# Rotated cross queries, a context norm that shares the first root chain, and split first transfers in a two-block cross-attention transformer kernel

### What does this kernel compute?

```python
# block L0 (rope in both attentions), H=16 heads of DH=64, D=128, context 32 x 96 per batch
attn_in  = adaln(x, cond, ln1, g1, b1)
x        = attn(attn_in, attn_in, sa_wq, sa_wkv, sa_wo, sa_bo) + x
cross_in = adaln(x, cond, ln1, g1, b1)
ctx_n    = ln(context, ca_lnc_w, ca_lnc_b)
x        = attn(cross_in, ctx_n, ca_wq, ca_wkv, ca_wo, ca_bo) + x
h        = gelu(adaln(x, cond, ln2, g2, b2) @ ff_w1 + ff_b1, approximate=False)
x        = h @ ff_w2 + ff_b2 + x

def rope(x, sin, cos):              # on q and k of every head
    xe, xo = x[..., ::2], x[..., 1::2]
    return stack((xe*cos - xo*sin, xe*sin + xo*cos), -1).reshape(x.shape)
# attn(xq, ctx): softmax(rope(q) @ rope(k).T * DH**-0.5) @ v @ wo + bo

# block L1 (no rope): self-attention, cross-attention with the raw context, gated GELU feed-forward
```

### Which lines change?

- Context norm: its statistics become a fifth column of the arrays of the first norm, so that one root chain serves both; the three steps that make `ctx_n` move from place 201 of the order to place 65. The context is loaded second; its scale and shift get a semaphore of their own.
- Cross queries: for ten of the sixteen (chunk, pair) steps, VectorE swaps neighbours (`rsh`) instead of a copy or a sine product, GpSimd multiplies by the sines and adds to the cosine product (`rsum`), and the scores are one product instead of two.
- Transfers: block 0's conditioning weights come in two halves, each with its own products (`ada`, `ada2`); SyncE waits for the first half before it issues weight chunks 3, 4 and 5 (5 was ScalarE's), and for the rope tables before it issues the rest.
- `warm` steps: 39 instead of 35; ten instead of nine at the start, two new ones at 622 and 626 after block 0's self-attention, and 25 instead of 24 behind block 1's.
- A new table of start numbers for all steps. Of it the diff below shows the lines of the steps named here.

```diff
--- before.py
+++ after.py
-CHAIN = 10
 THIRD_ORDER = 0.375
 SINE_POOL = (0, 2, 4, 6)
+ROPED = tuple((0, p) for p in range(PAIRS)) + ((1, 0), (1, 4))
 PJ_SLOTS = 4
...
+def sine_by(c, p):
+
+    return "roped" if (c, p) in ROPED else "pool" if p in SINE_POOL else "vector"
...
-WARMS = 35
+WARMS = 39
 
 
 STARTS = {
-    "warm": (14, 17, 18, 20, 22, 23, 26, 28, 30, 782, 784, 1063, 1065, 1067, 1069, 1071, 1073, 1077, 1079, 1083,
-        1085, 1087, 1089, 1092, 1095, 1097, 1098, 1107, 1110, 1111, 1113, 1115, 1117, 1121, 1123),
...
-    "ada": (9, 253),
...
-    "vec2": (27,),
-    "ctxn": (201,),
...
+    "warm": (11, 13, 18, 20, 21, 22, 24, 25, 28, 31, 622, 626, 790, 792, 1071, 1073, 1075, 1077, 1079, 1081,
+        1085, 1087, 1091, 1093, 1095, 1097, 1100, 1103, 1105, 1106, 1115, 1118, 1119, 1121, 1123, 1125,
+        1129, 1131, 1139),
...
+    "ada": (8, 533),
...
+    "ada2": (48,),
+    "vec2": (53,),
+    "ctxn": (65,),
...
-    "cq": (553, 604, 606, 593, 598, 619, 624, 628, 641, 642, 644, 653, 659, 664, 672, 679),
...
-    "cs": (590, 612, 617, 621, 625, 633, 640, 647, 655, 661, 667, 674, 681, 685, 688, 693, 1082),
...
+    "cq": (590, 594, 602, 591, 608, 620, 633, 639, 647, 648, 654, 661, 667, 673, 679, 687),
...
+    "rsh": (595, 601, 610, 600, 613, 623, 636, 643, 652, 674),
+    "rsum": (598, 611, 624, 603, 617, 629, 644, 650, 657, 677),
+    "cs": (604, 618, 630, 632, 637, 640, 651, 658, 665, 670, 675, 681, 689, 693, 697, 701, 1090),
...
...
 
@@ -675,19 +687,24 @@
             x_rows, out_rows = (x.rearrange("(t p) d -> p t d", p=P) for x in (x_in, x_out))
 
             sp.dma_start(x_sb[:, 0:GT, :], x_rows[:, 0:GT, :]).then_inc(x_loaded[0], 16)
+            sp.dma_start(ctx_sb[:, :], ctx_in).then_inc(ctx_loaded, 16)
             sp.dma_start(condT[:, :], cond_in).then_inc(cond_loaded, 16)
             sp.dma_start(cols[0][:, :], colp[0]).then_inc(cond_loaded, 16)
-            sp.dma_start(raw_cols[:, RAW_ADA[0] * N:RAW_ADA[0] * N + 4 * D], w128[0][:, columns_of(0, "ada")]
-                         ).then_inc(ada_in[0], 16)
-            sp.dma_start(rope_cs[:, :], tables).then_inc(rope_in, 16)
-            for c in (3, 4):
-                sp.dma_start(source(c), w128[0][:, chunk_columns(c)]).then_inc(w_in[c], 16)
+            ada_cols = columns_of(0, "ada").start
+            for m in range(2):
+                sp.dma_start(raw_cols[:, RAW_ADA[0] * N + 2 * m * D:RAW_ADA[0] * N + 2 * (m + 1) * D],
+                             w128[0][:, ada_cols + 2 * m * D:ada_cols + 2 * (m + 1) * D]).then_inc(ada_in[2 * m], 16)
+                if m == 0:
+                    sp.dma_start(rope_cs[:, :], tables).then_inc(rope_in, 16)
+                    sp.wait_ge(ada_in[0], 16)
+                    for c in (3, 4, 5):
+                        sp.dma_start(source(c), w128[0][:, chunk_columns(c)]).then_inc(w_in[c], 16)
+                    sp.wait_ge(rope_in, 16)
             for li in range(LAYERS):
                 sp.dma_start(bias_rows[li][:, :, :].rearrange("p a d -> p (a d)"),
                              rowp[li][0:1, 0:3 * D].broadcast_to([P, 3 * D])).then_inc(rows_in, 16)
             sp.dma_start(cols[1][:, :], colp[1]).then_inc(rows_in, 16)
-            sp.dma_start(ctx_sb[:, :], ctx_in).then_inc(ctx_loaded, 16)
-            sp.dma_start(lnc[:, :], rowp[0][0:1, 3 * D:3 * D + 2 * CD].broadcast_to([J, 2 * CD])).then_inc(ctx_loaded, 16)
+            sp.dma_start(lnc[:, :], rowp[0][0:1, 3 * D:3 * D + 2 * CD].broadcast_to([J, 2 * CD])).then_inc(lnc_loaded, 16)
             sp.dma_start(raw_cols[:, RAW_ADA[1] * N:RAW_ADA[1] * N + 6 * D], w128[1][:, columns_of(1, "ada")]
                          ).then_inc(ada_in[1], 16)
...
 
+            def cross_rope(c, p):
+                tile, swapped = cq_cos[:, p % CQ_RING, :], cq_sin[:, p % CQ_RING, :]
+                pool.wait_ge(S["cq_swapped"], at("cq_swapped", "rsh", c, p))
+                pool.wait_ge(S["cq_cos"], at("cq_cos", "ra", c, p))
+                pool.tensor_tensor(swapped, swapped, sin[:, c * W:c * W + W], ALU.mult).then_inc(S["cq_turned"], 1)
+                pool.wait_ge(S["cq_turned"], at("cq_turned", "rsum", c, p))
+                pool.tensor_tensor(tile, tile, swapped, ALU.add).then_inc(S["cq_roped"], 1)
...
-            def conditions(li):
-                pe.wait_ge(ada_in[li], 16)
-                if li == 0:
-                    pe.wait_ge(cond_loaded, 16 * 2)
-                claim("ada", li)
-                for m in range(6 if li else 4):
+            def conditions(li, second=False):
+                step = ("ada2",) if second else ("ada", li)
+                pe.wait_ge(ada_in[2 if second else li], 16)
+                pe.wait_ge(cond_loaded, 16 * 2)
+                claim(*step)
+                for m in range(6) if li else (2, 3) if second else (0, 1):
                     at_col = RAW_ADA[li] * N + m * D
-                    ins = pe.matmul(pj("ada", li)[:, m:m + 1], raw_cols[:, at_col:at_col + D], condT[:, :],
+                    ins = pe.matmul(pj(*step)[:, m:m + 1], raw_cols[:, at_col:at_col + D], condT[:, :],
                                     start=True, stop=True)
                 ins.then_inc(S["pj_full"], 1)
...
                     cs = slice(p * 2 * J, (p + 1) * 2 * J)
+                    roped = sine_by(c, p) == "roped"
                     for t in range(GT):
                         ts = slice(t * P, t * P + P)
-                        pe.matmul(out[:, t, cs], cq_cos[:, p % CQ_RING, ts], k_diag[:, p, :], start=True, stop=False)
-                        ins = pe.matmul(out[:, t, cs], cq_sin[:, p % CQ_RING, ts], k_diag_s[:, p, :], start=False,
-                                        stop=True)
+                        ins = pe.matmul(out[:, t, cs], cq_cos[:, p % CQ_RING, ts], k_diag[:, p, :], start=True,
+                                        stop=roped)
+                        if not roped:
+                            ins = pe.matmul(out[:, t, cs], cq_sin[:, p % CQ_RING, ts], k_diag_s[:, p, :], start=False,
+                                            stop=True)
                 ins.then_inc(S["cs_full"], 1)
...
-            for c in (0, 1, 2, 5):
+            for c in (0, 1, 2):
                 act.dma_start(source(c), w128[0][:, chunk_columns(c)]).then_inc(w_in[c], 16)
...
         def _(dve):
+            dve.memset(mv[:, N // P, :], 0.0)
+
             def modulate_first(m):
 
                 if m:
+                    dve.wait_ge(S["pj_full"], at("pj_full", "ada2"))
                     dve.wait_ge(S["vecs_made"], at("vecs_made", "vecs", 0))
-                a, col, vec = pj("ada", 0), cols[0], vecs[0]
+                a, col, vec = pj("ada2") if m else pj("ada", 0), cols[0], vecs[0]
                 n = (0, 2)[m]
...
 
             def norm_context():
-                half_v, sq_v, y, var = (ctx_root[:, i:i + 1] for i in range(4))
-                dve.wait_ge(ctx_loaded, 16 * 2)
-                dve.bn_stats(ctx_stats[:, :], ctx_sb[:, :]).then_inc(ctx_step, 1)
+                at_row = N // P
+                dve.wait_ge(S["chain"], at("chain", "root", 0, 0, 0, 2))
+                dve.wait_ge(lnc_loaded, 16)
+                dve.tensor_scalar(ctx_n[:, :], ctx_sb[:, :], mv[0:J, at_row, 0:1], rstd[0:J, at_row:at_row + 1], ALU.subtract,
+                                  ALU.mult).then_inc(ctx_step, 1)
                 dve.wait_ge(ctx_step, 1)
-                dve.bn_aggr(ctx_mv[:, :], ctx_stats[:, :]).then_inc(ctx_step, 1)
-                root_start(dve, ctx_mv[:, 1:2], var, half_v, y, ctx_step, 2)
-                root_newton(dve, half_v, sq_v, y, ctx_step, 4)
-                root_third_order(dve, var, sq_v, y, ctx_step, 7)
-                dve.wait_ge(ctx_step, CHAIN + 1)
-                dve.tensor_scalar(ctx_n[:, :], ctx_sb[:, :], ctx_mv[:, 0:1], y, ALU.subtract, ALU.mult).then_inc(ctx_step, 1)
-                dve.wait_ge(ctx_step, CHAIN + 2)
                 dve.tensor_tensor(ctx_n[:, :], ctx_n[:, :], lnc[:, 0:CD], ALU.mult).then_inc(ctx_step, 1)
-                dve.wait_ge(ctx_step, CHAIN + 3)
+                dve.wait_ge(ctx_step, 2)
                 dve.tensor_tensor(ctx_n[:, :], ctx_n[:, :], lnc[:, CD:2 * CD], ALU.add).then_inc(S["ctx_ready"], 1)
...
-
+                if (li, n, c) == (0, 0, 1):
+                    dve.wait_ge(ctx_loaded, 16)
+                    dve.bn_stats(ctx_stats[:, :], ctx_sb[:, :])
                 dve.drain()
+                if (li, n, c) == (0, 0, 1):
+                    dve.bn_aggr(mv[0:J, N // P, :], ctx_stats[:, :])
                 for t in range(c * GT, c * GT + GT):
                     ins = dve.bn_aggr(mv[:, t, :], stats[:, t, :])
                 ins.then_inc(S["chain"], 1)
...
             def root(li, n, c, part):
-                ts = slice(c * GT, (c + groups(li, n) if (li, n) == (0, 0) else c + 1) * GT)
...
+
+            def cross_swap(c, p):
+                dve.wait_ge(S["pj_full"], at("pj_full", "cq", c, p))
+                k = c * PAIRS + p - CQ_RING
```

(138 more changed lines are left out.)

30 lines of the change are left out of this document (17 added, 13 removed), and 39 rows, old and new, of the table STARTS.

### Where does the old version spend its time?

How to read it: one execution, slowest core, us unless ns; L and a number is a source line. 1 busy time by engine, 2 the same in 40 slices (tenths; PEclk the granted TensorE clock), 3 DMA queues, 4 the chain that set the end, 5 groups by cost and what they waited for, 6 DMA issues and landing times.

```text
span 321.5 us, 6196 instructions; the slowest of 8 cores (306.2 to 321.5 us)
## 1 busy us (share of the span) xinstructions
PE 283.4 (88%) x2068; PEld 219.7 (68%) x2068; DVE 192.7 (60%) x491; ACT 188.0 (58%) x460; POOL 80.4 (25%) x95
## 2 busy tenths in 40 slices
PE   0597889799999999899899969898999999997775
PEld 0574656469685766568599958796866666676675
DVE  3679866986655867462163984458845465225552
ACT  2234998667887879887101422563899798800222
POOL 2047888767463215300011200010000000000000
PEclk9999999979999999999965995899999999999899
DMA  6995112002211001010110062001000100100000
GB/s 123 273 208 157 42 43 84 18 17 50 64 40 51 17 20 40 31 29 4 35 66 0 3 169 61 0 3 33 2 1 19 33 17 20 35 17 2 0 0 16
DMA packets 10926, 14.81 MB, mean 46 GB/s; under 512 B 1936, under 2 KB 7184, under 8 KB 10896
## 3 DMA queue, kind: packets, MB, share of 16 engines
q1 hardware_dynamic: 10048, 13.25, 15.5%
q10 hardware_dynamic: 848, 1.18, 1.7%
HBM read 14.24 MB, written 0.18 MB: 45 GB/s over the span
## 4 chain that ended last, share of the span: by engine, by line
PE 66%; DVE 14%; issue 7%; DMA 5%; ACT 5%; POOL 3%; SPq 1%; DVEq 0%; ACTq 0%
PE pj_bank L991 12%; PE pj_bank L1014 12%; PE s_pair L981 10%; PE pj_bank L839 4%; PE pj_bank L1026 4%; DMA raw<-w 3%; PE pj_bank L1072 3%; PE pj_bank L840 3%; PE pj_bank L841 3%; PE s_pair L1053 2%; PE pj_bank L847 2%; PE pj_bank L1083 2%; PE pj_bank L876 2%; PE s_pair L1052 2%; PE pj_bank L895 2%
## 5 line engine op out<-in xcount | busy, mean ns | idle before, releaser
L1485 DVE TENSOR_REDUCE negmax<-s_pair 128x2 f32<-128x1024 f32 x48 | 58.4, 1220 | 29.3 <-PE s_pair L981 29.1
L1248 ACT ACTIVATE probs<-s_pair,negmax 128x512 f32<-128x512 f32 x96 | 65.4, 686 | 5.7 <-DVE negmax L1485 4.7
L1258 ACT COPY pT<-pj_bank 128x512 f32<-128x512 f32 x96 | 52.8, 587 | 15.4 <-PE pj_bank L991 15.0
L991 PE MATMUL pj_bank<-ident,probs 128*128 128x128 f32 x384 | 54.3, 280 | 1.0 <-DVE oT L1512 1.0
L991 PEld LDWEIGHTS pj_bank<-ident,probs 128*128 128x128 f32 x384 | 41.7, 141 | 16.6 <-issue 11.8
L1014 PE MATMUL pj_bank<-pT,v_sb 128*64 128x256 f32 x384 | 46.7, 385 | 0.2 <-ACT v_sb L1226 0.2
L1014 PEld LDWEIGHTS pj_bank<-pT,v_sb 128*64 128x64 f32 x384 | 25.6, 136 | 16.1 <-issue 3.7
L981 PE MATMUL s_pair<-k_hi,q_hi 64*128 64x512 f32 x96 | 23.9, 494 | 1.0 <-DVE k_lo L1481 1.0
L784 POOL TENSOR_TENSOR x_own<-x_own,bias_rows 128x256 f32<-128x256 f32 x2 | 1.5, 728 | 92.4 <-DVE h_f L1448 92.4
L790 POOL TENSOR_TENSOR rot_q<-rot_q,rope_cs 128x256 f32<-128x256 f32 x16 | 13.3, 830 | 41.1 <-DVE rot_q L1476 41.1
L1219 ACT CAST h_hi<-h_f 128x256 fp32r<-128x256 f32 x10 | 4.1, 406 | 31.9 <-DVE h_f L1456 31.8
(11 more groups left out here) (197 smaller groups left out, 594.5 us busy)
## 6 DMA issues: line engine op xcount, KB each, us to landing
r_sb<-r_s SPq DMA_DIRECT2D x48, 64.0 KB, 2.6
stage<-w SPq DMA_DIRECT2D x11, 256.0 KB, 2.8
raw<-w SPq DMA_DIRECT2D x3, 384.0 KB, 13.7
raw<-w ACTq DMA_DIRECT2D x4, 256.0 KB, 8.8
wo<-wo SPq DMA_DIRECT2D x2, 512.0 KB, 9.1
raw<-w SPq DMA_DIRECT2D x3, 256.0 KB, 9.8
rope_cs<-tables SPq DMA_DIRECT2D x1, 544.0 KB, 10.6
f<-f SPq DMA_DIRECT2D x2, 256.0 KB, 9.1
```

The lines of the kernel that those rows point to most:

```text
L991: ins = pe.transpose(pj("t", u, head, kk)[:, at_col:at_col + P], probs[:, u % 2, t, head, kt * P:(kt + 1) * P], ident[:, :])
L1248: act.activation(probs[:, u % 2, t, head, :], scores("sm", u, t)[:, head, :], ACT.Exp, bias=negmax[:, u % 2, t, head:head + 1], accum_out= ...
L1258: act.copy(pT[:, u % 2, head, 2 * kk:2 * kk + 2, :], pj("t", u, head, kk).rearrange("p (k q) -> p k q", q=W)).then_inc(S["pt_act"], 1)
L1485: dve.tensor_reduce(negmax[:, u % 2, t, :], scores("sm", u, t)[:, :, :], AX_X, ALU.max, negate=True).then_inc(S["max_made"], 1)
```

### How long did it take before?

| what | value |
|---|---|
| spans of the eight cores | 306.2 to 321.5 us |
| mean granted TensorE clock of the cores | 0.952 (the slowest core) to 0.993 (the 306.2 us core) |
| PE busy | 283.4 us, 88% |
| DVE busy | 192.7 us, 60% |
| ACT busy | 188.0 us, 58% |
| POOL busy | 80.4 us, 25% |
| chain that ended last | PE 66%, DVE 14%, issue 7%, DMA 5%, ACT 5%, POOL 3% |

### What happened to the run time?

Change in run time: +1.9%.

The changed kernel took 327.57 us (median of 14 runs; lowest 325.47), the kernel before 325.63 us (median of 14 beside it; its first three had a median of 322.53). The ratio is 1.019, 95% interval 1.014 to 1.025: slower by 1.9%.

What follows compares the result with a forecast made beforehand. TensorE, 88% busy, was taken to bound the kernel. 322.5 - 2 (start) - 4 (context norm) + 1 (its moved steps) - 3 (cross-attention) + 0.5 (fillers) = 315, put at 315.5 us; range 309.5 to 321.5 us.

Steps and rivals of the forecast that it cites:

- The cross-attention: Block 0's cross-attention: 40 sine products fewer give 5 us, GpSimd's two passes a pair cost some back, 3 us gain kept.
- The strongest other way that it named: Context's scale lands late, VectorE waits at the start, GpSimd's pairs starve TensorE in cross-attention, clock falls as before: 324 us.
- The context norm: At 58 to 64 us: sharing the root removes most of TensorE's idle and clock loss, 4 us; three moved steps cost 1.
- The start: Kernel's start: with half the conditioning weights to wait for, projections begin 2 to 3 us earlier; 2 us gain passed on.
- The slowest core: Slowest of eight cores sets the time; clock falls differ between them, so some gain may not reach it: 315.5, not 315.

### Why was the prediction wrong?

The forecast was 315.5 us, in a range of 309.5 to 321.5, faster by over 2% at even odds, from 322.5 us for the kernel before. The kernel became 1.9% slower: 327.57 us, against 325.63 for the kernel before beside it. Below, the median core is the median over all cores of all runs of a kernel: 315.9 us before, 321.9 after.

**The main cause.** The ten rotated cross queries took 40 sine products off TensorE in block 0's cross-attention, and gave GpSimd 20 passes of 0.73 us for those pairs instead of six. Those products had helped to keep TensorE full while VectorE normed the second chunk. Without them TensorE was 4.34 us busy of the 7 us from 162 us on, on the slowest core, at full clock (6.82 us before, on the core that kept full clock there); then its clock fell, at 168 to 172 us on seven of the eight cores, from 2.4 to 1.2 GHz, and on four cores of the profiled run it stayed there for 34 to 38 us on end, on a fifth for 27; before, no piece was longer than 13.7 us. With the rotation alone undone in the changed kernel, the median core took 316.5 us instead of 321.9, and the kernel 323.23. With the rotation alone put into the kernel before, the median core went from 315.9 to 322.1 us. With six fillers more in the same stretch of the changed kernel the median core was at 316.6 us; with each rotated product issued twice, at 316.6 too (beside 315.5 for the kernel before on that chip). All four agree on 5 to 6 us, and the last two, in which GpSimd kept all its passes, point to the clock as the way. In whole times, the changed kernel took 324.07 us with the fillers and 325.01 us with the products issued twice. Of these two only the fillers' ratio to the kernel before, 0.983 to 1.002, lies clear of the changed kernel's 1.014 to 1.025.

**The cross-attention (forecast: 40 products less give 5 us, GpSimd takes 2 back, 3 us gained).** This is the step that failed, in sign: about 5.4 us lost (321.9 - 316.5). The forecast took the price of the products, 10.8 us for 42 of them, halved for overlap, from the slowest core, where the clock stood at 0.66 between 160 and 180 us; the other seven cores had the full clock there. At full clock the products were worth nothing: from the start of the first to that of the last score product it took 23.2 us on the one core of the changed kernel that kept the full clock, and 22.3 to 22.7 us on all cores with the rotation undone, though TensorE had 40 products more to do. The forecast saw GpSimd's two passes a pair, but did not ask what TensorE would do in the time given back, which was, on the slowest core, to stand idle for 1.6 us for the second chunk's norm, 1.1 us for GpSimd and 0.9 us for the low part of h. It also took VectorE's swap to stand for a copy of VectorE's own; for six of the ten pairs the copy was ScalarE's, and VectorE, which makes that norm, got six passes of 0.44 us more. Where the clock fell on top, the matmuls that followed cost more: the same stretch took 29.6 to 30.6 us on five cores. The strongest other way that it named had this mechanism (pairs starve TensorE, the clock falls), but "as before", at 324 us, and tied to a late scale of the context that did not come: it was priced as one short fall and not as a long one.

**The context norm (forecast: 4 us gained, 1 given back).** Right in kind. The wait of 2.45 us is gone, TensorE is busy for 19.38 us of the 20 from 60 us on instead of 17.55 on every core, and the clock there went from 0.91 to 1.00 on the slowest one. With the shared root alone in the kernel before, the median core was 2.5 us faster, less than the 4 us and within what its single runs scatter; by the slowest core that run was inconclusive (0.981 to 1.008). The context's scale was not late: VectorE went from the step before straight into the norm. But the three steps took 0.85, 0.70 and 0.78 us in the busy start, 2.3 us, in front of the keys' low part that the first scores wait for.

**The start (forecast: 2 us gained).** Wrong. The low part of h was ready 1.6 us earlier, but 32 fillers, 4.76 us, held TensorE until 17.87 us and let only part of that through, and the first scores started 1.6 us later on the slowest core, at 29.71 us for 28.09. The new order puts products of the value weights ahead of the queries', so VectorE waited 3.4 to 4.5 us for its first query projection on the eight cores (2.1 to 3.5 before), and the three steps of the context's norm then stand ahead of the keys' low part. Between 20 and 60 us TensorE was busy for 31.1 to 32.5 us on the cores, for 34.0 to 35.0 us before. These rows put the loss into the order of the steps behind the transfers; that order was not tried alone. With the rotation undone, the changed kernel's median core is at 316.5 us, 0.6 us behind the kernel before: of the 5 us that the forecast expected from start and norm together, none can be seen. Worked out from these medians, of the median core's 6.0 us in all the rotation is 5.4 and the shared root -2.5; what is left, 3.1 us, is an estimate for the new order, the start and the transfers together, and they were not tried one by one.

**The slowest core.** The forecast said that some of the gain may not reach it. It is worse than that: by the slowest core alone none of the five kernels built to take the change apart can be told from the kernel before (every interval holds 1), though their median cores differ from it by 0.6 to 6.2 us.

**The clock that stayed low.** On the slowest core TensorE was 24.32 us busy of the 25 us from 180 us on, and the clock was 0.50 all through:

```profile
180.00:205.00 25.00, 24.32 (x121) 23.01 (x121) 13.34 (x37) 5.47 (x10) 1.45 (x2) 0.50 0.28 74
```

The Trainium skill, TensorE: Matmul & The Clock Gate, Part 1: The HAM clock gate, says that the share of clock pulses that reach the array depends on how busy TensorE has been of late. The fall fits that on most cores: it came behind 4.34 busy us of 7 on the slowest core, though core 3, with 4.50, did not fall until 189 us. The stretch above does not fit it, if busy is what the profile reads as busy; the measurement decides.

### What carries over to other kernels?

Before work is taken off TensorE, look at what it will wait for in the time that is saved: where products cover another engine's chain, the products were free, and without them the clock can fall for far longer than the gap. Price them on a core that has the full clock in that stretch. Products that no one reads, put into that gap, can be worth more than they cost (six filler steps took 5.3 us off the median core of the changed kernel, though that made it no faster than the kernel before). And judge a change on eight cores by the median of all cores and their clocks beside the slowest core, or the draw of which core loses its clock hides it.
